# One block for the three stages of an attention, feed-forward, attention kernel, with SBUF addresses given by hand

### What is the reference?

```python
# stage 1: cross attention of the latents on ctx and latents
h = concatenate([ctx, x], axis=1)                  # 8 x 512 x 512
q = (x @ q_w + q_b); k, v = split(h @ kv_w + kv_b)  # heads of 32
attn = softmax(where(mask, q k^T / 32, -inf))
mid = (attn v) @ out_w + out_b + x
# stage 2: feed-forward on the normed rows
n = mid * rsqrt(mean(mid**2) + eps) * postnorm_w
y1 = gelu(n @ w1 + b1) @ w2 + b2 + x               # 512 -> 2048 -> 512
# stage 3: cross attention over channels (256), length 512, heads of 16
q = Wq y1; k = Wk ctx; v = Wv ctx
y = Wo (softmax(q^T k / 4) v) + bo + y1
```

### What was edited?

The three functions no longer open blocks. Each returns a `Stage` of five functions (one for each engine) that take a list of pieces of work, and `plan` writes one order of pieces for all engines. `program` opens one block, and each engine walks that order. Every SBUF tensor has an address written by hand, so that a tensor of a later stage lies where one of an earlier stage is free by then; waits on the semaphores of the earlier stage guard each of them. The identity matrix is shared. `wait_apart` and its extra wait on a `started` semaphore go, and the repeated turns are written out unit by unit. The feed-forward's constants, its first weight chunks, and the norm of its first pair go between the last units of the first attention, and its transposes and first M1 tiles around the last AV and output products. In the last pair of the feed-forward, "hooks" hold the second attention's loads, splits, projections, its first unit's scores and maxima (`SE`, in banks 0 and 1), and the values; ten scores of the second unit follow the last M2. In the feed-forward the banks of M1, the transposes and the sums are other ones.

```diff
-def wait_apart(eng, started, *waits):
-
-
-    values = [value if isinstance(value, int) else eng.to_reg(value) for _, value in waits]
-    eng.wait_ge(started, 1)
-    for (sem, _), value in zip(waits, values):
-        eng.wait_ge(sem, value)
-
...
+    CHUNK_KB = [(0, 4, 8, 12), (93, 97, 101, 105), (109, 113, 117, 121), (125, 129, 133, 137),
+                (141, 145, 149, 153), (157, 161, 165, 169), (181, 185, 189, 193), (24, 28, 56, 60)]
+    W1_hi = [sb(f"W1_hi{c}", [P, FT, CHUNK], CHUNK_KB[c][0], F32R) for c in range(CHUNKS)]
+    W1_lo = [sb(f"W1_lo{c}", [P, FT, CHUNK], CHUNK_KB[c][1], F32R) for c in range(CHUNKS)]
+    W2_hi = [sb(f"W2_hi{c}", [P, 2, F], CHUNK_KB[c][2], F32R) for c in range(CHUNKS)]
+    W2_lo = [sb(f"W2_lo{c}", [P, 2, F], CHUNK_KB[c][3], F32R) for c in range(CHUNKS)]
...
+            if kind == "W":
+                c = x
+                act.wait_ge(w_loaded[c % 2], 32 * (c // 2 + 1))
+                for free in {1: before.slots[1:2], 2: before.slots[2:3], 3: before.slots[3:4],
+                             4: before.pt_free[0:1], 5: before.pt_free[1:2], 6: [before.out_read],
+                             7: [before.out_read]}.get(c, []):
+                    act.wait_ge(*free)
+                act.activation(W1_hi[c][:, :, :], stage1[:, c % 2, :, :], ACT.Copy).then_inc(w_hi, 1)
+                act.activation(W2_hi[c][:, :, :], stage2[:, c % 2, :, :], ACT.Copy).then_inc(w_hi, 1)
...
+            if kind == "C":
+                sp.wait_ge(*before.stacked)
+                sp.wait_ge(*before.projected)
...
+            if kind == "WL":
+                c = x
+                if c >= 2:
+                    sp.wait_ge(w_lo, 2 * (c - 1))
+                sp.dma_start(stage1[:, c % 2, :, :], w1.rearrange("(t p) n -> p t n", p=P)
+                             [:, :, c * CHUNK:(c + 1) * CHUNK]).then_inc(w_loaded[c % 2], 16)
+                sp.dma_start(stage2[:, c % 2, :, :], w2.rearrange("(t p) n -> p t n", p=P)
+                             [:, 2 * c:2 * c + 2, :]).then_inc(w_loaded[c % 2], 16)
...
+    EARLY = [(0, i) for i in range(NST // 2)]
+    HEAD = {"load x": [("XL", 0, 0)],
+            "split x": [("X", 0, 0), ("X", 0, 1)],
+            "load w": [("WL", 0, 0)],
+            "split w": [("W", m, 0) for m in range(4)],
+            "fixed 0": [("FIX", 0, 0), ("FIX", 1, 0)],
+            "project": [("Q", 0, 0), ("K", 0, 0), ("SPLIT", 0, 0), ("STACK", 0, 0), ("STACK", 0, 1)],
+            "fixed 1": [("FIX", 2, 0), ("FIX", 3, 0)],
+            "ones": [("ONES", 0, 0)]}
+    for e, (u, i) in enumerate(EARLY):
+        HEAD[f"early {e}"] = [("SE", u, i)]
+    HEAD["project 1"] = [("Q", 1, 0), ("K", 1, 0), ("SPLIT", 1, 0)]
+    HEAD["values 0"] = [("VE", 0, 0)]
+    HEAD["max"] = [("M", 0, 0), ("STACK", 1, 0)]
+    HEAD["values 1"] = [("VE", 0, 1), ("XL", 1, 0)]
+    HEAD["zeros"] = [("ZERO", 0, 0)]
+    HEAD["next x"] = [("X", 1, 0), ("X", 1, 1)]
+    HEAD["ahead"] = [("S", 1, i) for i in range(AHEAD)]
...
+        def claim(c):
+
+            if c.use >= len(GEN):
+                pe.wait_ge(gen_released, c.use - len(GEN) + 1)
+            else:
+                pe.wait_ge(before.acc_read, 4 * LAST + (2, 3)[c.use])
+                pe.wait_ge(before.gelu_done, 64)
+            return GEN[c.use % len(GEN)]
...
+            if kind == "SE":
+                e = EARLY.index((v, x))
+                if x == 0:
+                    pe.wait_ge(fixed_rows, v + 1)
+                    pe.wait_ge(stack_loaded[v], STACK)
+                if e == 0:
+                    pe.wait_ge(ring_done, 2)
                 else:
...
+                    pe.wait_ge(early_read, e)
+                q, pair = x // PAIRS, x % PAIRS
+                for a in (1, 0):
+                    rows = slice(a * HALF, a * HALF + STACKED)
+                    mm = pe.matmul(psum[:, EARLY_BANK + 1 - a, :], QKS[rows, v, pair, q * P:(q + 1) * P],
+                                   QKS[rows, v, pair, L:2 * L], start=True, stop=True)
+                mm.then_inc(early_filled, 1)
+            if kind == "S":
...
+            if kind == "SE":
+                e = EARLY.index((v, x))
+                dve.wait_ge(early_filled, e + 1)
+                dve.tensor_reduce(mx[:, v % 2, x // PAIRS, x % PAIRS:x % PAIRS + 3:2],
+                                  psum[:, EARLY_BANK:EARLY_BANK + 2, :], AX_X, ALU.max).then_inc(early_read, 1)
...
+def plan(first, first_parts, middle, last, last_parts):
+
+    out = [(first, part) for part in first_parts[:30]]
+
+    def m(*todo):
+        out.append((middle, list(todo)))
+
+    def z(*names):
+        for name in names:
+            out.append((last, last_parts[name]))
+
+    m(("C", 0, 0), ("L", 0, 0), ("WL", 0, 0))
+    out.append((first, first_parts[30]))
+    m(("W", 0, 0), ("WL", 0, 1), ("N", 0, 0))
+    out.append((first, first_parts[31]))
+    m(("W", 0, 1), ("WL", 0, 2), ("N", 0, 1), ("ROOT", 0, 0))
+    out.append((first, first_parts[32]))
+    av0, av1, add, av2, norm, out0, out1 = [[s] for s in first_parts[33]]
+    out.append((first, av0 + av1 + add))
+    m(*[("T", 0, x) for x in range(4)], ("W", 0, 2), ("M1", 0, 0))
+    out.append((first, av2 + norm))
+    m(("M1", 0, 1), ("M1", 0, 2), ("M1", 0, 3))
+    m(("WL", 0, 3))
+    out.append((first, out0 + out1))
+    EARLY = 4
+    HOOKS = {(1, 0): ["load x"], (2, 0): ["split x"], (4, 0): ["load w"], (6, 0): ["split w", "fixed 0"],
+             (7, 0): ["project"], (8, 0): ["fixed 1"], (12, 0): ["ones"]}
+    for e, slot in enumerate([(10, 0), (10, 2), (11, 0), (11, 2), (12, 2), (13, 0), (13, 2), (14, 0)]):
+        HOOKS.setdefault(slot, []).append(f"early {e}")
+    HOOKS[14, 2] = ["project 1", "values 0", "max"]
+    HOOKS[15, 0] = ["values 1", "zeros"]
+    HOOKS[15, 2] = ["next x", "ahead"]
+    for p in range(4):
+        for f in range(16):
+            z(*HOOKS.get((f, 0), []) * (p == 3))
+            if p == 0 and f % 2 == 0 and 2 <= f <= 10:
+                m(("W", 0, f // 2 + 2))
+            if p == 0 and f in (0, 3, 5, 7):
+                m(("WL", 0, {0: 4, 3: 5, 5: 6, 7: 7}[f]))
+            if f == 1 and p < 3:
+                m(("L", p + 1, 0))
+            if f == (9 if p == 0 else 2):
+                m(("R", p, 0))
+            if f == 6 and p < 3:
+                m(("N", p + 1, 0), ("N", p + 1, 1), ("ROOT", p + 1, 0))
+            if f >= 14 and p < 3:
+                m(("T", p + 1, 2 * (f - 14)), ("T", p + 1, 2 * (f - 14) + 1))
+            z(*HOOKS.get((f, 1), []) * (p == 3))
+            m(("M2", p, f))
+            z(*HOOKS.get((f, 2), []) * (p == 3))
+            if f + 2 < 16 and not (p == 0 and f + 2 < EARLY):
+                m(("M1", p, f + 2))
+        if p < 3:
+            m(("M1", p + 1, 0), ("M1", p + 1, 1))
+    for u in range(32):
+        z(u)
+    z("end")
...
-        mlp(nc, psum, y_mid, aps["latents"], aps["w1"], aps["w2"], aps["b1"], aps["b2"], aps["norm_w"],
-            y_mlp)
-        attention1(nc, psum, y_mlp, aps["ctx"], aps["wq1"], aps["wk1"], aps["wv1"], aps["wo1"],
-                   aps["bo1"], y)
+    with ExitStack() as ctx:
+        psum = ctx.enter_context(nc.psum_tensor("ps", [P, 8, BANK], F32))
+        ident = nc.alloc_sbuf_tensor_at("ident", [P, P], F32, offset=SBUF_BASE + 206 * KB)
+        first, first_parts, first_done = attention0(nc, ctx, psum, ident, aps["latents"], aps["hT"], aps["mask"],
+                                                    aps["wq0"], aps["wk0"], aps["wv0"], aps["wo0"], aps["b_qkv"],
+                                                    aps["b_out"], y_mid)
+        middle, middle_done = mlp(nc, ctx, psum, ident, first_done, y_mid, aps["latents"], aps["w1"], aps["w2"],
+                                  aps["b1"], aps["b2"], aps["norm_w"], y_mlp)
+        last, last_parts, last_done = attention1(nc, ctx, psum, ident, middle_done, y_mlp, aps["ctx"], aps["wq1"],
+                                                 aps["wk1"], aps["wv1"], aps["wo1"], aps["bo1"], y)
+        PLAN = plan(first, first_parts, middle, last, last_parts)
+
+        block = ctx.enter_context(nc.Block())
...
```

More of the change, by code:

```diff
@@ L29 @@
 MASKED = -1.0e30
+KB = 1024
+SBUF_BASE = 16512
+Stage = namedtuple("Stage", "tensor scalar vector gpsimd sync")
 def split_product(pe, out, w_hi, w_lo, m_hi, m_lo, first, last):
@@ new lines, in attention0 @@
+    mrow = sb("mrow", [HPG, LAT], 205, F32R)
+    ones = sb("ones", [P, D], 206.5)
+    bias = sb("bias", [P, 3, FT], 206.75)
+    mx = sb("mx", [P, QT, HPG], 207)
+    mask_d = nc.dram_tensor("mask_rows", (B, 1, HPG, KEYS), F32, kind="Internal").ap()
+    mask_i = xb[0:B, 0, 0:KEYS - LAT].bitcast(I32)
+    mask_r = bo[0:B, :]
+    stagew = PT[:, :, :].rearrange("p (m s) n -> p m (s n)", m=4)
+    w_loaded = [sem(f"w_loaded{m}") for m in range(4)]
+    small_loaded = sem("small_loaded")
+    bo_loaded = sem("bo_loaded")
@@ new lines, in attention0 @@
+    w_hi = sem("w_hi")
+    w_lo = sem("w_lo")
+    masked = sem("masked")
+    mask_stored = sem("mask_stored")
```

(291 more changed lines are left out.)

1952 lines of the change are left out of this document (756 added, 1196 removed), and 3 rows, old and new, of the table START.

### What did one profiled run look like?

How to read it: one execution, slowest core, us unless ns; L and a number is a source line. 1 busy time by engine, 2 the same in 40 slices (tenths; PEclk the granted TensorE clock), 3 DMA queues, 4 the chain that set the end, 5 groups by cost and what they waited for, 6 DMA issues and landing times. The chain is left out here.

```text
span 1554.3 us, 20676 instructions
## 1 busy us (share of the span) xinstructions
PE 1351.0 (87%) x7712; PEld 889.0 (57%) x7712; DVE 913.1 (59%) x1144; ACT 649.5 (42%) x1174; POOL 583.4 (38%) x576
## 2 busy tenths in 40 slices
PE   5898989989898974399999999956999998999983
PEld 3676766667676752287888888842444443444331
DVE  5487878787787866313232321146777766777750
ACT  3233334333333322244333322213776766677771
POOL 3143434333443424254100101043467646657533
PEclk9899999999999977599999999976999999999996
DMA  5433433343333320430202001027464565554421
GB/s 188 106 91 89 113 97 89 103 112 94 99 96 90 90 62 14 155 135 28 82 1 82 0 4 51 0 86 130 68 130 112 95 128 111 88 136 84 105 64 56
DMA packets 71475, 134.58 MB, mean 87 GB/s; under 512 B 17944, under 2 KB 23456, under 8 KB 71376
## 3 DMA queue, kind: packets, MB, share of 16 engines
q1 hardware_dynamic: 62864, 123.15, 32.4%
q0 software_dynamic: 8224, 9.52, 2.2%
q10 hardware_dynamic: 288, 0.59, 0.1%
HBM read 56.65 MB, written 13.21 MB: 45 GB/s over the span
## 5 line engine op out<-in xcount | busy, mean ns | idle before, releaser
L1298 DVE TENSOR_REDUCE a_mx<-ps 128x2 f32<-128x1024 f32 x256 | 308.7, 1222 | 108.8 <-PE ps L1196 108.8
L1260 ACT ACTIVATE a_PT<-ps 128x512 f32<-128x512 f32 x512 | 272.5, 595 | 106.5 <-PE ps L1216 106.2
L245 POOL TENSOR_TENSOR a_PT<-a_PT 128x256 f32<-128x256 f32 (+1 forms) x128 | 148.8, 1191 | 294.0 <-PE ps L353 294.0
L1216 PE MATMUL ps<-a_QKS 49*128 49x512 f32 x512 | 197.7, 462 | 21.1 <-DMA a_QKS<-a_mrow 12.4
L1196 PE MATMUL ps<-a_QKS 48*128 48x512 f32 x512 | 197.9, 480 | 16.4 <-DMA a_QKS<-a_srcM 12.1
L842 DVE TENSOR_TENSOR m_g_lo<-m_g,m_g_hi 128x512 fp32r<-128x512 f32 x64 | 46.8, 731 | 265.5 <-ACT m_g_hi L788 265.0
L1216 PEld LDWEIGHTS ps<-a_QKS 49*128 49x128 f32 x512 | 82.7, 189 | 181.2 <-ACT a_PT L1260 120.5
L449 DVE TENSOR_REDUCE a_mx<-ps 128x1 f32<-128x512 f32 x256 | 163.3, 679 | 31.6 <-PE ps L306 31.2
L405 ACT ACTIVATE a_PT<-ps 128x512 f32<-128x512 f32 x256 | 137.7, 593 | 75.9 <-PE ps L333 74.2
L1226 PE MATMUL ps<-a_PT,a_V 128*32 128x512 f32 x1024 | 138.9, 615 | 0.2 <-ACT a_PT L1260 0.2
L784 ACT ACTIVATE m_g<-ps,m_b_col 128x512 f32<-128x512 f32 x64 | 44.1, 689 | 222.8 <-PE ps L36 222.7
(11 more groups left out here) (139 smaller groups left out, 2614.0 us busy)
## 6 DMA issues: line engine op xcount, KB each, us to landing
a_QKS<-a_srcM SPq DMA_DIRECT2D x128, 128.0 KB, 5.1
a_QKS<-a_srcA SPq DMA_DIRECT2D x126, 96.0 KB, 2.1
a_QKS<-a_srcB SPq DMA_DIRECT2D x126, 96.0 KB, 2.2
a_QKS<-a_srcC SPq DMA_DIRECT2D x126, 96.0 KB, 2.2
a_stage<-hT SPq DMA_DIRECT2D x32, 256.0 KB, 3.0
m_stage<-w SPq DMA_DIRECT2D x16, 512.0 KB, 4.6
a_QKS<-a_srcA SPq DMA_DIRECT2D x64, 128.0 KB, 4.4
a_recips<-recips_rows POOLq DMA_DIRECT2D x32, 256.0 KB, 3.8
```

What stands on the lines that cost most here:

```text
L245: eng.tensor_tensor(PT[:, head, 0:n], PT[:, head, 0:n], PT[:, head, n:2 * n], ALU.add).then_inc(step_sem, 1)
L1216: pe.matmul(psum[:, bank, :], QKS[rows, slot, pair, L + kt * P:L + (kt + 1) * P], QKS[rows, slot, pair, 0:L], start=True, stop=True).then_ ...
L1260: act.activation(PT[:, kt, 2 * a + pair, :], psum[:, c.piece % ST_BANKS, :], ACT.Exp, scale=SCALE).then_inc(ring_done, 1)
L1298: dve.tensor_reduce(mx[:, v % 2, q, pair:pair + 3:2], psum[:, bank:bank + 2, :], AX_X, ALU.max).then_inc(gen_released, 1)
```

### What were the times without the change?

| | |
|---|---|
| median of 3 runs | 1556.58 us |
| the profiled execution | 1556.16 us |
| its span | 1554.3 us |
| TensorE busy | 1351.0 us (87%) |
| VectorE (DVE) busy | 913.1 us (59%) |
| ScalarE (ACT) busy | 649.5 us (42%) |
| GpSimd (POOL) busy | 583.4 us (38%) |

### What happened to the run time?

The kernel now needs 4.0% less time.

The changed kernel takes 1494.94 us, the median of 4 runs (1490.04 to 1502.61), against 1556.95 us before (4 runs). The ratio is 0.9604 with a 95% interval of 0.956 to 0.9647: 62 us, or 4.0%, faster. The forecast was 1497 us.

What follows compares the result with a forecast made beforehand. TensorE was taken to bound the kernel inside each stage, serial chains across the barriers at the two joints. Gains of 29 + 34 - 3 = 60 us gave 1497 us, range 1482 to 1516.

Steps and rivals of the forecast that it cites:

- The first joint: First attention into feed-forward, 58 us: first M1 40 us earlier, 7 and 4 us taken back, net gain 29 us.
- What falls behind the first M1: At the first joint, the output projection (24 products) and last denominators come after the first M1, taking back 7 us.
- The delay of the last units: End of first attention: POOL's chunk splits, DVE's norm work and the square root among exponentials cost an estimated 4 us.
- The second joint: Feed-forward into second attention, 53 us: 12 us stay as work, 7 us behind the last product, net gain 34 us.
- The 3 us for stalls around the hooks: Last feed-forward stretch: DVE, ACT and POOL have room for the hoisted work; 3 us taken off for stalls.
- The steady stretches: Parts of the kernel away from the joints: they keep their instructions; no gain or loss was put in the sum.
- the forecast of 60 us: Whole kernel: total gain from both joints less hook stalls, 29 + 34 - 3 = 60 us.
- The way to a slower kernel: Both joints: a wait in one engine's order blocks TensorE longer than the barriers cost, about 1565 us; chance of slower 0.03.

### Why was the prediction right, and where its steps missed?

The main cause of the 62 us: two serial chains, in which TensorE stood nearly idle, now run while TensorE has products to do. They stand at the two joints, between the first attention and the feed-forward and between the feed-forward and the second attention. With the one block and the hand-given addresses kept, but nothing laid over the joints and the second attention's start in its old form, the kernel took 1545.64 us against 1561.43 before (ratio 0.9897); with the overlap it takes 1494.94 us (ratio 0.9604). So the overlap is worth 2.9 of the 4.0 points, some 46 us, and 54.7 of 62.6 us between the profiled executions. The block boundaries are the smaller part: without them the wait ahead of the feed-forward's transposes went only from 22.91 to 20.88 us, and the one ahead of the second attention's first projection from 14.60 to 12.23.

In what follows M1 and M2 are the feed-forward's two products, ST is the scores of an attention that its exponentials read, and the mark is the M2 of the first pair at which the kernel was at 710.89 us before and is at 683.71 now.

- **The first joint, forecast as 40 - 7 - 4 = 29 us, gave 27.2.** The first M1 was put 40 us earlier than before, less 4 for a delay of the attention's last units, so 36; it came 34.8 us earlier (622.87 instead of 657.64). 2.0 of these are no gain of the joint: the last unit's first ST was already that much earlier, and with identical pieces up to there three other traces have it between 591.1 and 593.3 us. TensorE waited 4.11 us ahead of the last transposes because DVE worked through its four additions of the last unit (4.63 us) before it corrected the first ones. The forecast named this order of DVE's work and put the first M1 at 618 us with it, 622 with the delay; it came at 622.87. What falls behind the first M1 was forecast as 7 us and is 7.6: from the first M1 to the mark it is 60.8 us and was 53.3, of which the output products and denominators make some 6.0 (5.4 + 0.6) at the full clock.

- **The delay of the last units, an estimate of 4 us, was 5.2 us.** From the last unit's first ST to the end of its last, it was 6.7 us before (593.74 to 600.42) and is 11.8 now (591.71 to 603.56). The timeline of ScalarE in the changed kernel shows what stands ahead of that unit's exponentials:

```profile
592.50 1.04 ACT L620 ACTIVATE m_W_hi<-m_stage 128x1024 fp32r<-128x1024 f32 x1
593.44 1.04 ACT L621 ACTIVATE m_W_hi<-m_stage 128x1024 fp32r<-128x1024 f32 x1
594.50 1.28 ACT L624 ACT_TABLE_LOAD   x1
596.53 0.20 ACT L624 ACTIVATE m_root<-m_mean 128x4 f32<-128x4 f32 x1 [0.74 <-DVE m_mean L658]
596.75 1.28 ACT L331 ACT_TABLE_LOAD   x1
598.04 2.08 ACT L331 ACTIVATE a_PT<-ps 128x512 f32<-128x512 f32 x4
```

  A weight split of 2 us, then a square root of 0.20 us that costs two table loads of 1.28 us and a wait for DVE: the exponentials start at 598.04. The Trainium skill, ScalarE: Activation LUTs, section What ACT_TABLE_LOAD costs, has 1283 ns for the load, which the trace bears out, and a drain of about 1380 ns with each switch, which it does not: the exponential starts 1.29 us after the second load began.

- **The second joint, forecast as 53 - 12 - 7 = 34 us, gave 48.2 - 12.5 = 35.7.** The moved work was sized at 12 us and made the feed-forward 12.5 us longer; what stays behind the last M2 was sized at 7 us and is 5.2. With the first unit's scores and maxima, and what hangs on them, left behind the last M2, the kernel took 1515.3 us, so laying these under the feed-forward is worth 20 us.

- **The 3 us for stalls around the hooks, the places in the feed-forward's last pair where the second attention's first work was put, stood in the wrong place.** In the last pair of the feed-forward the moved work made no wait: in a window of 20 us there TensorE was busy for 19.97. The stall came later: the first unit of the second attention waits 4.57 us for POOL's split of the next batch, and that unit lost 4.6 us. POOL itself was idle for 9.24 us ahead of the split. It waited for the batch's load, which SyncE could send only at 1007.46 us, since in its order the load stands behind the small DMA of the first unit's row maxima. The step that failed is that free time on DVE, ACT and POOL was looked at, and the order of the loads on SyncE was not. No run moved that load alone, so what an earlier place would give back is not shown.

- **The steady stretches were to keep their time.** The traces differ by 4.3 us there, behind the first unit. Identical pieces took 466.9 to 475.3 us in the traces of kernels with one block, so this is not an effect that the runs can show. By its steps the forecast of 60 us stands against 27.2 + 35.7 - 4.6 = 58.3; these 4.3 us make it the 62.6 of the two traces. That the sum came so near is in part luck.

- **The way to a slower kernel**, a wait in one engine's order that blocks TensorE, exists, but is small: 3.17 us at the last exponentials, 4.11 us at the transposes and 4.57 us behind the second joint, 12 us in all, against the 27.2 and 48.2 us by which the two joints became shorter.

What stays open: by the medians the kernel with one block and no overlap is 10 to 22 us faster than the one before; the two profiled executions differ by 7.9 us, 5.2 of them at the joints. Whether the rest belongs to the boundaries, to the extra waits on a start semaphore that are gone, or to the variation between executions, was not settled.

### What carries over to other kernels?

A boundary between stages costs what the serial chain behind it costs (load, split, projection, maxima), and little of that is the barrier: taking both boundaries away and keeping the order gave back 5.2 us at the joints, while laying the chains under the stage before made the second joint alone 48.2 us shorter. A form that is good in the shade of another stage may be bad in the open: with one pair of banks for the early scores a pair took 2.11 us instead of 1.13 when they stood alone, and that kernel, whose order also sends the next batch's load late, took 12 us more than the one before. When pieces are laid over a joint, look also at what they do to the single order of the small engines: a square root among exponentials, additions ahead of a correction, a load queued behind a DMA that waits for row maxima.

### What did the runs show of the hardware?

- The excursion of ScalarE from exponentials to one square root of 0.20 us took 2.56 us of table loads (1.28 us each way). In the last unit of the first attention TensorE then waited 3.17 us for the exponentials.
- TensorE's clock fell inside the short second joint too: the scores at 1003.92 ran in 0.73 us for four and 0.50 us a pair, and from 1007.04 on a pair took 0.80 us, with waits of 1.25 and 0.64 us on DVE ahead; the window 1000 to 1020 us has a granted clock of 0.67, a mix of the two levels of 1.2 and 2.4 GHz. The change shortens the stretches at the lower clock (the mean granted clock went from 0.932 to 0.946); it doesn't remove them.
- At the lower level, matmuls of 512 columns start 0.43 us apart (624.31, 624.74). The Trainium skill, TensorE: Matmul & The Clock Gate, section Back-to-back issue gap, has N / 1.2 ns for N columns at this level, an estimate of 427 ns, and the trace agrees. At the upper level they start 0.227 us apart here (632.33, 632.56 and on); the same section of the Trainium skill has 0.216 us for an isolated one and about 0.131 us for a sustained stream, and the trace bears out neither, the second least.
